# Openings of the two cross-attention layers in a four-block transformer: constants before statistics, parts split and stored half by half

## The chip, the cores and the metric

One core of a Trainium2 chip. The metric is the device time of one execution in microseconds, lower is better; a kernel's time is the median of several executions. Times inside an execution come from the hardware profiler and count from the start of its span.

## The reference, cut

`x` is 8 sequences of 512 tokens with 256 features, and `ctx` is a second input of the same shape. Four residual blocks follow one another; each normalises `x`, attends to `ctx` and then runs a feed-forward part. The two attention layers that the change is about are the conditioned cross-attentions of blocks 0 and 2, L0x and L2x (16 heads of 16 features):

```python
q, k, v = split(query @ Wq.T + bq), split(ctx @ Wk.T + bk), split(ctx @ Wv.T + bv)
scores = einsum('bhqd,bhkd->bhqk', q, k)
scores = (scores * tau[:, :, None, None] + delta[:, None, None, :]) / sqrt(16)
x = x + merge(softmax(scores) @ v) @ Wo.T + bo          # query = layernorm(x)
...
x = x + L0_xcond(layernorm(x), ctx, ctx, tau, delta)    # L0x
x = x + L0_ffn(layernorm(x))                            # L0f, quantised gated
x = x + L1_xcond(ctx, layernorm(x), lens, p_t)          # L1x, windowed
x = x + L1_ffn(layernorm(x))                            # L1f, 16 experts, top 2
x = x + L2_xcond(layernorm(x), ctx, ctx, tau, delta)    # L2x
x = x + L2_ffn(layernorm(x), g_info)                    # L2f, grouped self-attention
x = x + L3_xcond(ctx, layernorm(x), lens, p_t)          # L3x, windowed
x = x + L3_ffn(layernorm(x))                            # L3f, 8 experts, top 1
```

## The kernel before, in words

All of `x` stays in SBUF in the tile `X` (8 batches of 4 tiles of 128 tokens). The eight layers run one after the other, each as a method per engine (`sync`, `tensor`, `vector`, `scalar`, `gpsimd`) whose instructions stand in program order; engines meet at semaphores alone, so the order in which a method is written is the order of the work. One class, `Attention`, makes L0x, L2x and, with `grouped` set, L2f. L2x has a `prior`: the output of L1f must first be gathered row by row for each batch (GpSimd's indirect DMAs, line 2163) and added to `X` (VectorE, line 2174).

**One batch.** VectorE computes the statistics of layernorm (lines 159 to 168), GpSimd the power that turns a variance into `rstd` (line 211), VectorE applies both (line 201). TensorE transposes the result (job `xt`, line 652), ScalarE copies it out (line 779). TensorE projects queries (`q`, line 660), keys (`k`, the same line) and values (`v`, line 667), two jobs of each, one for each half `r` of the features. ScalarE takes a query or key half out of PSUM (line 789): the rounded bf16 part, and the whole in f32 in `qf` or `kf`. So that the scores have f32 precision from bf16 products, each is split into three bf16 parts that sum to it, in `QP` and `KP`: two more roundings, three subtractions for a half. VectorE splits the keys of batch 0 (line 894 on), GpSimd everything else (lines 814, 816, 820). SP stores the parts in DRAM (line 460) and loads them back as stacks (lines 471 and 474): in `QS` and `KS` a head's parts lie above one another on the partitions, so that one product forms all the part products.

**Edge rows.** From partition 96 on (`BIASROW`) the stacks carry rows for the bias `delta`, split into three parts `dP` by VectorE (lines 887 to 891) and stored and loaded by SP (lines 449 and 482), and for the row maxima (line 487). They are set first: VectorE fills the edge of `QS` with ones (in `clear`, line 956) and scales it by a column of `rowc` (line 959); ScalarE fills the edge of `KS` (line 706). The tile `nmS` takes the negated maxima. The two tiles of values, `V`, are zeroed and get a column of ones in each head (lines 878 to 883); only then does VectorE raise `ready`, on which ScalarE waits before its first copy.

**Maxima and loop.** Ahead of the loop TensorE forms the first 32 score tiles of batch 0 (heads 0 to 7, line 574), whose maxima VectorE takes (line 981). The loop over batches, heads and query tiles then forms scores (line 604), exponentials on ScalarE (line 752), products with the values (line 620) and the maxima of the heads to come. The jobs of later batches are spread over the loop by the table `SIDE`. Those of batches 0 and 1 (`HEAD`) all run before the first maximum:

```python
for b in range(2):
    for kind, r in self.HEAD[2 * g:]:
        self.side_tensor(pe, kind, b, r)
```

Before an exponential ScalarE waits for the score tile (line 751) and, twice in a head, for the values products that free its place in the ring (line 749).

**SP at the start.** It issues five loads of constants, all of `X` (4.2 MB) the first of them (line 2841), then the weights that L0x needs at once (line 421), the context of batch 0 (line 429) and the late weights (lines 435, 438). VectorE, TensorE and ScalarE wait for the constants and for the weights of line 421 (`w_in`), and L2f's `clear` waits for the late ones (`late_in`).

## Time and profile before

| | us |
|---|---|
| median of 3 runs | 3699.12 |
| lowest, highest | 3695.24, 3707.69 |
| the profiled execution | 3694.9 |
| its span | 3693.1 |
| TensorE busy | 3005.1 (81%) |
| VectorE busy | 2176.9 (59%) |
| ScalarE busy | 1654.8 (45%) |
| GpSimd busy | 741.5 (20%) |

The mean granted clock of TensorE is 0.894 of full speed. The span is what the profiler saw of one execution, and the profiled execution's own time is 1.8 us longer. Busy shares are averages over eight layers with different limits. L0x opens in the first 113 us, where line 751's first exponential stands, L2x from some 1552 us on, and L2f from 2210 us on, when SP issues their loads.

### The profile page before, as it was taken

How to read it: one execution, taken by the hardware profiler on the slowest of the kernel's cores; microseconds unless marked ns; L12 is line 12 of the kernel's file. 1: busy time of each engine (PE TensorE's matmuls, PEld its weight loads, DVE VectorE, ACT ScalarE, POOL GpSimd, SP SyncE). 2: the span in 40 equal slices, each digit the busy share in tenths (PEclk: the TensorE clock that was granted, in tenths of full speed). 3: DMA queues.
4: the chain of work that ended last, by engine and by line, in shares of the span. 5: the costliest groups of instructions: out<-in, count | busy, mean ns of one | idle time of the engine just before them, and what ended most of it. 6: DMA issues, size and time to landing. Idle time of an engine off the chain costs nothing.

```text
span 3693.1 us, 45811 instructions
## 1 busy us (share of the span) xinstructions
PE 3005.1 (81%) x14840; PEld 1578.2 (43%) x14841; DVE 2176.9 (59%) x4708; ACT 1654.8 (45%) x3038; POOL 741.5 (20%) x984
## 2 busy tenths in 40 slices
PE   5999997791876777559999983589999887798998
PEld 2334332440765545323333323434344336665555
DVE  6777775679443755467787744376666644552223
ACT  2766664467311123236666651346666551221221
POOL 3232210000010543252432101211212101003003
PEclk8999999896877579869999996789999997799999
DMA  4322221013012223343323200122222201322113
GB/s 126 90 76 76 82 70 35 1 63 108 1 49 82 92 85 97 98 102 92 90 79 99 69 24 30 55 76 74 85 59 68 62 10 53 119 88 75 39 40 107
DMA packets 179391, 260.72 MB, mean 71 GB/s; under 512 B 26666, under 2 KB 145747, under 8 KB 178547
## 3 DMA queue, kind: packets, MB, share of 16 engines
q1 hardware_dynamic: 165618, 221.37, 19.9%
q0 software_dynamic: 13568, 36.72, 3.3%
q8 instruction: 117, 1.92, 0.2%
q14 instruction: 88, 0.71, 0.1%
HBM read 169.81 MB, written 87.39 MB: 70 GB/s over the span
## 4 chain that ended last, share of the span: by engine, by line
PE 65%; DVE 14%; ACT 9%; issue 5%; POOL 4%; DMA 2%; SPq 1%; ACTq 0%; DVEq 0%; POOLq 0%
PE psB L620 9%; PE psS L604 8%; PE psB L574 6%; PE psS L2508 4%; PE psB L660 3%; ACT arena L752 3%; DVE arena L981 3%; PE psS L2014 2%; DVE arena L1765 2%; PE psB L2529 2%; PE psS L1259 2%; PE psS L660 2%; PE psS L1541 2%; PE psS L574 1%; ACT arena L789 1%
## 5 line engine op out<-in xcount | busy, mean ns | idle before, releaser
L752 ACT ACTIVATE arena<-psS 128x512 f32<-128x512 f32 x1536 | 875.0, 600 | 602.6 <-PE psS L604 599.2
L981 DVE TENSOR_REDUCE arena<-psB 128x1 f32<-128x512 f32 x1196 | 794.1, 685 | 320.7 <-PE psB L574 311.3
L604 PE MATMUL psS<-arena 103*128 103x512 bf16 x1536 | 592.3, 388 | 39.0 <-ACT arena L752 35.9
L574 PE MATMUL psB<-arena 101*128 101x512 bf16 x1196 | 480.4, 403 | 74.2 <-ACT arena L742 42.2
L620 PE MATMUL psB<-arena 128*32 128x512 f32 x3072 | 414.8, 613 | 4.9 <-ACT arena L752 4.9
L981 DVE TENSOR_REDUCE arena<-psS 128x1 f32<-128x512 f32 x340 | 232.9, 685 | 79.9 <-PE psS L574 77.4
L574 PEld LDWEIGHTS psB<-arena 101*128 101x128 bf16 x1196 | 117.7, 99 | 350.2 <-DVE arena L981 206.1
L604 PEld LDWEIGHTS psS<-arena 103*128 103x128 bf16 x1536 | 150.4, 99 | 234.0 <-ACT arena L752 148.8
L814 POOL TENSOR_TENSOR arena<-arena 128x256 bf16<-128x256 f32 x180 | 112.5, 657 | 583.6 <-ACT arena L789 552.1
L211 POOL TENSOR_TENSOR rstd<-lnA,nhalf 128x4 f32<-128x4 f32 x48 | 49.1, 1022 | 841.8 <-DVE lnA L168 605.0
L2508 PE MATMUL psS<-arena 128*128 x312 | 146.2, 612 | 22.2 <-ACT arena L2606 21.9
L574 PE MATMUL psS<-arena 101*128 101x512 bf16 x340 | 135.7, 399 | 19.7 <-DMA arena<-scr_d 11.0
L1765 DVE TENSOR_REDUCE arena<-arena 128x1 f32<-128x1024 f32 x96 | 116.0, 1211 | 45.2 <-ACT arena L1638 44.2
L2758 DVE TENSOR_TENSOR arena<-arena,psS 128x512 f32<-128x512 f32 x39 | 26.8, 688 | 190.9 <-ACT arena L2614 190.9
L660 PE MATMUL psB<-xnT,arena 128*128 128x512 f32 x168 | 89.8, 661 | 58.5 <-ACT xnT L779 37.8
L620 PEld LDWEIGHTS psB<-arena 128*32 128x32 f32 x3072 | 61.5, 108 | 145.8 <-issue 139.1
L2014 PE MATMUL psS<-arena 128*128 x320 | 92.5, 413 | 31.4 <-issue 30.1
L1608 PE MATMUL psS<-arena 128*128 128x256 f32 x192 | 44.4, 395 | 89.8 <-DVE arena L1832 89.8
L816 POOL TENSOR_TENSOR arena<-arena 128x256 f32<-128x256 f32 x180 | 114.0, 664 | 0.0
L829 POOL TENSOR_TENSOR arena<-arena 128x256 f32<-128x256 f32 x96 | 58.1, 637 | 277.4 <-PE psS L628 182.2
L820 POOL TENSOR_TENSOR arena<-arena 128x256 bf16<-128x256 f32 x180 | 112.1, 654 | 3.5
L2143 POOL DMA_INDIRECT arena<-scr_r,arena x80 | 75.9, 948 | 137.7 <-PE psB L2005 130.6
(525 smaller groups left out, 5220.0 us busy)
## 6 DMA issues: line engine op xcount, KB each, us to landing
scr_q<-arena SPq DMA_DIRECT2D x48, 384.0 KB, 2.9
scr_k<-arena SPq DMA_DIRECT2D x48, 384.0 KB, 4.0
arena<-scr_q SPq DMA_DIRECT2D x96, 192.0 KB, 2.9
arena<-scr_q SPq DMA_DIRECT2D x288, 64.0 KB, 2.8
arena<-scr_k SPq DMA_DIRECT2D x96, 192.0 KB, 3.2
arena<-scr_k SPq DMA_DIRECT2D x288, 64.0 KB, 2.9
scr_y<-arena SPq DMA_DIRECT2D x119, 128.0 KB, 1.7
arena<-in_ctxT SPq DMA_DIRECT2D x16, 512.0 KB, 3.9
```

The costliest lines, as they stand in the source:

```text
L574: pe.matmul(self.MB[m % len(self.MB)], self.QS[0:MAXROW, h, t * P:(t + 1) * P], self.KS[0:MAXROW, h, :], start=True, stop=True).then_inc(s ...
L604: pe.matmul(psS[:, n % self.NB, :], self.KS[0:self.USED, h, k * P:(k + 1) * P], self.QS[0:self.USED, h, :], start=True, stop=True).then_in ...
L620: ins = pe.matmul(psB[HP * j:HP * j + HP, 2, :], self.V[b % 2][:, k, h * VH:h * VH + HP], self.ring[:, self.slot[b * HT + i, j, k], :], st ...
L660: ins = pe.matmul(to, w[:, k, r * P:(r + 1) * P], x[:, k, :], start=(k == 0), stop=(k == KD - 1))
L752: a.activation(self.ring[:, self.slot[at], :], psS[:, n % self.NB, :], ACT.Exp).then_inc(self.s_exp, 1)
L814: q.tensor_tensor(to[1][:, k, c], f32[:, k, c], to[0][:, k, c], ALU.subtract)
L816: ins = q.tensor_tensor(f32[:, k, c], f32[:, k, c], to[0][:, k, c], ALU.subtract)
L820: ins = q.tensor_tensor(to[2][:, k, c], f32[:, k, c], to[1][:, k, c], ALU.subtract)
L981: v.tensor_reduce(self.nm[:, t, h:h + 1], self.MB[m % len(self.MB)], AXX, ALU.max, negate=True).then_inc(self.a_max, 1)
L1765: return v.tensor_reduce(self.mc[:, col, i:i + 1], src, AXX, ALU.max, apply_absolute_value=True)
L2014: ins = pe.matmul(psS[:, q % 2, 0:2 * I1], self.xgT[q % 2][:, k * P:(k + 1) * P], self.gu[:, bass.ds(e * KD + k, 1), :].rearrange("p a f - ...
L2508: ins = pe.matmul(self.banks(i)[:, c, :], self.xgT[i % 2][:, k * P:(k + 1) * P], w[:, bass.ds(e * KD + (KD + k), 1), :].rearrange("p a f - ...
```

## The change

It rewrites the openings of L0x and L2x, and three smaller things with them. In the diff `g` is 0 for these two layers, `self.prior` is set for L2x alone, and `KD` is 2.

- *Loads.* The identity goes first and `X` of batch 0 alone after it; the other 28 tiles of `X` are issued in L0x behind the late weights, with a semaphore of their own, `x_io`.
- *Constants.* In L0x GpSimd fills the edge of `QS`, `nmS` and `V` at the start. In L2x VectorE fills `QS` and `nmS` ahead of the gathered rows, and GpSimd fills `V` behind its first two gathers and the first `rstd`. The edge of `QS` is filled as 4096 words of 32 bits, two bf16 ones in each. A new function, `edge_rows`, makes the edge of `KS` on VectorE by scaling that of `QS`; ScalarE's fill of line 706 is gone from L0x and L2x. `ready` no longer waits for `V`.
- *Order on VectorE.* The scaled columns and the delta parts come before the statistics of batch 0.
- *Halves.* VectorE splits key half 0, query half 0 and key half 1 of batch 0 (`first_parts`), GpSimd splits query half 1. SP stores each as it is ready and loads the stacks of heads 0 to 7 from the first halves.
- *Batch 1.* Its jobs stand between the 32 first maxima (`SECOND`).
- *Elsewhere.* L2f's `clear` no longer waits for the late weights ahead of its fills, and fills the edge of `QS` as words; the part of `clear` that prepares the output bias is now `out_bias`. An exponential's second wait (line 749) is gone.

```diff
+            FIRST = ("xt", 0), ("xt", 1), ("q", 0), ("q", 1), ("k", 0), ("k", 1), ("v", 0), ("v", 1)
+            SECOND = {(0, 0, 1): ("xt", 1, 0), (0, 0, 3): ("xt", 1, 1), (0, 1, 2): ("q", 1, 0), (0, 2, 1): ("q", 1, 1),
+                      (0, 3, 0): ("k", 1, 0), (0, 3, 3): ("k", 1, 1), (1, 0, 3): ("rows", 0, 0), (1, 1, 2): ("v", 1, 0),
+                      (1, 2, 2): ("v", 1, 1)}
...
-                    mine |= {"d_p": 1, "d_scr": 16}
+                    mine |= {"d_p": 1, "d_scr": 16, "k_p": B + 2, "rest": 2 * B + 1 + (not self.prior), "ready": 1 if self.prior else 2}
...
                 else:
+                    if not self.prior:
+                        sp.dma_start(X[:, T:, :], A["x"].rearrange("b (t p) d -> p (b t) d", p=P)[:, T:, :]
+                                     ).then_inc(x_io, 16)
                     sp.wait_ge(self.d_p, base["d_p"] + 1)
                     sp.dma_start(scr_d, self.dP).then_inc(self.d_scr, 16)
...
+                        sp.wait_ge(wrote, at + b * 32 + (32 if g or b or t else 16))
...
                     sp.wait_ge(self.d_scr, base["d_scr"] + 16)
-                sp.wait_ge(self.edges, base["edges"] + 2)
-                stacks(0, 0)
+                    sp.wait_ge(self.k_p, base["k_p"] + 1)
+                    sp.dma_start(scr_k[0], self.KP[:, 0]).then_inc(self.k_scr, 16)
+                    sp.wait_ge(self.edges, base["edges"] + 1)
+                    stacks(0, 0, "k")
+                    stacks(0, 1, "k")
+                    context(1)
+                    sp.wait_ge(self.k_p, base["k_p"] + 2)
+                    sp.dma_start(scr_q[0], self.QP[:, 0]).then_inc(self.q_scr, 16)
+                    stacks(0, 0, "q")
+                    stacks(0, 1, "q")
+                    sp.wait_ge(self.k_p, base["k_p"] + 3)
+                    sp.dma_start(scr_k[1], self.KP[:, 1]).then_inc(self.k_scr, 16)
+                    sp.wait_ge(self.q_p, base["q_p"] + 1)
+                    sp.dma_start(scr_q[1], self.QP[:, 1]).then_inc(self.q_scr, 16)
+                    for u in range(2):
+                        sp.wait_ge(self.st_in[u], base["st_in"] + self.N_ST)
+                        sp.wait_ge(self.row_in[u], base["row_in"] + self.N_ROW)
+                    stacks(0, 2)
+                    stacks(0, 3)
+                    max_rows(0, 0)
...
-                pe.wait_ge(self.edges, base["edges"] + 2)
                     for j in range(HJ):
                         for q in range(T):
                             self.maxima(pe, 0, i, j, q)
-                        if i == 1 and j == 1:
+                            if not g and (i, j, q) in self.SECOND:
+                                self.side_tensor(pe, *self.SECOND[i, j, q])
...
-                    a.wait_ge(self.ready, base["ready"] + 1)
+                    a.wait_ge(self.ready, base["ready"] + (1 if self.prior else 2))
+                if not g:
+                    for kind, r in self.FIRST:
+                        self.side_scalar(a, kind, 0, r)
+                    for job in self.SECOND.values():
+                        self.side_scalar(a, *job)
...
-                if k == 0 or k == 2:
-                    last = max(self.freed[at], self.freed[at[0], at[1], k + 1])
-                    if last:
-                        a.wait_ge(self.o_ps, self.base["o_ps"] + last)
                 a.wait_ge(self.s_ps, self.base["s_ps"] + n + 1)
                 a.activation(self.ring[:, self.slot[at], :], psS[:, n % self.NB, :], ACT.Exp).then_inc(self.s_exp, 1)
...
-                def parts(b, kind):
+                fills = 0 if self.grouped else 2 if self.prior else 3
...
                 if not self.grouped:
-                    for b in range(2):
-                        if self.prior:
-                            self.prior.gather(q, b)
+                    if self.prior:
+                        self.prior.gather(q, 0)
+                        self.prior.gather(q, 1)
+                    else:
+                        q.memset(self.QS[BIASROW:P].bitcast(F32), BF16_ONES).then_inc(self.rest, 1)
+                        q.wait_ge(self.rest, base["rest"] + 1)
+                        q.memset(self.nmS, 0.0).then_inc(self.ready, 1)
+                        self.clear_values(q)
+                    self.norm.gpsimd(q, 0)
+                    if self.prior:
+                        self.clear_values(q)
+                    q.wait_ge(self.rest, base["rest"] + fills - 1)
+                    for V in self.V:
+                        ins = q.memset(V[:, :, 0:H * VH].rearrange("p t (h e) -> p t h e", e=VH)[:, :, :, DH:DH + 1], 1.0)
+                    ins.then_inc(self.rest, 1)
+                    self.norm.gpsimd(q, 1)
+                    q.wait_ge(self.rest, base["rest"] + fills)
+                else:
+                    q.wait_ge(self.ready, base["ready"] + 1)
...
-                    parts(b, "q")
+                    if b == 0 and not self.grouped:
+                        parts(0, "q", range(1, KD))
+                    else:
+                        parts(b, "q")
                     if b:
...
-                    self.added(v, 0)
-                    self.norm.stats(v, ch, 0)
+                    if self.prior:
+                        v.memset(self.QS[edge].bitcast(F32), BF16_ONES)
+                        ch.link(v.memset(self.nmS, 0.0))
                     ch.link(v.tensor_scalar(self.tauq, cols[:, 0:B], DH ** -0.5, None, ALU.mult))
...
+                    if self.prior:
+                        self.edge_rows(v, edge)
+                    self.added(v, 0)
+                    self.norm.stats(v, ch, 0)
+                    self.norm.apply(v, 0)
+                    if not self.prior:
+                        v.wait_ge(self.ready, base["ready"] + 2)
+                        self.edge_rows(v, edge)
+                    self.first_parts(v, ch, "k", 0)
+                    self.added(v, 1)
+                    if not self.prior:
+                        v.wait_ge(x_io, 16)
+                    self.norm.stats(v, ch, 1)
+                    self.first_parts(v, ch, "q", 0)
+                    self.first_parts(v, ch, "k", 1)
+                    v.wait_ge(self.side_ps, self.at["xt", 0, 1][0])
+                    self.norm.apply(v, 1)
+                    self.out_bias(v, ch)
...
+            def clear_values(self, q):
+                for V in self.V:
+                    ins = q.memset(V, 0.0)
+                ins.then_inc(self.rest, 1)
...
+            def edge_rows(self, v, edge):
+                v.tensor_scalar(self.KS[edge], self.QS[edge], self.rowc[edge, 1:2], None, ALU.mult)
+                v.tensor_scalar(self.QS[edge], self.QS[edge], self.rowc[edge, 0:1], None, ALU.mult).then_inc(self.edges, 1)
...
+            def first_parts(self, v, ch, kind, r):
+                f32, to, at = (self.qf, self.QP, self.Q_AT) if kind == "q" else (self.kf, self.KP, self.K_AT)
+                f32, to = f32[:, r, :], [to[:, r, k, :] for k in at]
+                v.wait_ge(self.side_a, self.at[kind, 0, r][1])
+                v.tensor_tensor(to[1], f32, to[0], ALU.subtract)
+                ch.link(v.tensor_tensor(f32, f32, to[0], ALU.subtract))
+                v.tensor_tensor(to[2], f32, to[1], ALU.subtract).then_inc(self.k_p, 1)
...
             def clear(self, v, ch, edge):
+                v.memset(self.nmS, 0.0)
+                for V in self.V:
+                    ch.link(v.memset(V, 0.0))
+                    v.memset(V[:, :, 0:H * VH].rearrange("p t (h e) -> p t h e", e=VH)[:, :, :, DH:DH + 1], 1.0)
+                v.memset(self.QX[edge], 1.0)
+                v.memset(self.one2, 1.0)
+                ch.link(v.memset(self.QS[edge].bitcast(F32), BF16_ONES))
+                ch.link(v.tensor_scalar(self.QX[edge], self.QX[edge], self.rowc[edge, 0:1], None, ALU.mult))
+                v.tensor_scalar(self.QS[edge], self.QS[edge], self.rowc[edge, 0:1], None, ALU.mult).then_inc(self.edges, 1)
+                self.out_bias(v, ch)
...
+            def out_bias(self, v, ch):
                 v.wait_ge(self.late_in, self.base["late_in"] + self.N_L)
-                v.memset(self.nmS, 0.0)
                 v.memset(self.one3, 1.0)
-                if self.grouped:
-                    for V in self.V:
-                        ch.link(v.memset(V, 0.0))
-                        v.memset(V[:, :, 0:H * VH].rearrange("p t (h e) -> p t h e", e=VH)[:, :, :, DH:DH + 1], 1.0)
-                    v.memset(self.QX[edge], 1.0)
-                    v.memset(self.one2, 1.0)
-                ch.link(v.memset(self.QS[edge], 1.0))
-                if self.grouped:
-                    ch.link(v.tensor_scalar(self.QX[edge], self.QX[edge], self.rowc[edge, 0:1], None, ALU.mult))
-                v.tensor_scalar(self.QS[edge], self.QS[edge], self.rowc[edge, 0:1], None, ALU.mult).then_inc(self.edges, 1)
...
         @block.sync
         def _(sp):
             xv = A["x"].rearrange("b (t p) d -> p (b t) d", p=P)
-            for to, src in ((X[:], xv), (ident[:], A["ident"]), (iota[:], A["iota"]),
+            for to, src in ((ident[:], A["ident"]), (X[:, 0:T, :], xv[:, 0:T, :]), (iota[:], A["iota"]),
                             (cols[:], A["cols"]), (lens[:], A["lens"])):
                 sp.dma_start(to, src).then_inc(consts_in, 16)
```

SP, from the first wait of its opening in L0x. A row is a line, an operation and its tiles (`arena` is where the layers' own tiles lie, `scr_k`, `scr_q` and `scr_d` are in DRAM). Before:

```order
L449 DMA scr_d<-arena 8x1536
L460 DMA scr_q<-arena 128x1536 x2
L460 DMA scr_k<-arena 128x1536 x2
L429 DMA arena<-in_ctxT 128x1024
L471 DMA arena<-scr_q 48x4x512
L474 DMA arena<-scr_q 16x4x512 x3
L471 DMA arena<-scr_k 48x4x512
L474 DMA arena<-scr_k 16x4x512 x3
L482 DMA arena<-scr_d 3x4x512
```

And now, to the last stack of queries that a first maximum needs:

```order
L460 DMA X<-in_x 128x28x256
L463 DMA scr_d<-arena 8x1536
L526 DMA scr_k<-arena 128x1536
L489 DMA arena<-scr_k 48x4x512
L492 DMA arena<-scr_k 16x4x512 x3
L500 DMA arena<-scr_d 3x4x512
L489 DMA arena<-scr_k 48x4x512
L492 DMA arena<-scr_k 16x4x512 x3
L500 DMA arena<-scr_d 3x4x512
L440 DMA arena<-in_ctxT 128x1024
L532 DMA scr_q<-arena 128x1536
L489 DMA arena<-scr_q 48x4x512
```

Before, all four stores of parts stood ahead of the first stack. Now one store of keys does, and the ten stack loads and the context of batch 1 stand ahead of the store of query half 0.

TensorE, the first maxima of L0x (line 574 before, 616 now). Before:

```order
L667 MATMUL psB<-arena 128x256 x4
L667 MATMUL psS<-arena 128x256 x4
L574 MATMUL psB<-arena 128x512 x2
L574 MATMUL psS<-arena 128x512
L574 MATMUL psB<-arena 128x512 x2
```

And now:

```order
L616 MATMUL psB<-arena 128x512 x2
L694 MATMUL psB<-ident,xn 128x128 x4
L616 MATMUL psS<-arena 128x512
L616 MATMUL psB<-arena 128x512
L694 MATMUL psS<-ident,xn 128x128 x4
L616 MATMUL psB<-arena 128x512
L616 MATMUL psS<-arena 128x512
L616 MATMUL psB<-arena 128x512
L702 MATMUL psB<-xnT,arena 128x512 x2
```

Transposes (line 694) and projections (line 702) of batch 1 stood ahead of all maxima and now stand between them.

VectorE, the opening of L2x behind the last instruction of L1f. Before:

```order
L2264 TENSOR_TENSOR arena<-arena 128x128
L2174 SCALAR_TENSOR_TENSOR X<-arena,X 128x256 x8
L159 BN_STATS bst<-X 128x6 x4
L162 TENSOR_TENSOR lnA<-bst 128x4
L163 TENSOR_TENSOR lnA<-bst 128x4
L164 TENSOR_TENSOR lnA<-bst 128x4
```

And now:

```order
L938 MEMSET arena 32x4096
L939 MEMSET arena 128x256
L940 TENSOR_SCALAR arena<-cols 128x8
L942 TENSOR_SCALAR arena<-arena 128x2 x8
L944 TENSOR_SCALAR arena<-arena 8x512
L945 CAST arena<-arena 8x512
L946 TENSOR_TENSOR arena<-arena 8x512
L947 TENSOR_TENSOR arena<-arena 8x512
L948 TENSOR_TENSOR arena<-arena 8x512
L1022 TENSOR_SCALAR arena<-arena 32x8192
L1023 TENSOR_SCALAR arena<-arena 32x8192
L2265 SCALAR_TENSOR_TENSOR X<-arena,X 128x256 x8
```

The fills, the columns, the delta parts and the two scalings of the edge now stand ahead of the add of batch 0 (line 2174 before, 2265 now).

## Rows read from the trace of the kernel before

**Rows 1.** Windows: stretch, us, busy (count) by engine, PEclk, DMA share, GB/s

```profile
65.40:85.40 20.00, 16.82 (x37) 3.59 (x35) 19.43 (x34) 1.16 (x2) 11.99 (x21) 0.62 0.19 40
```

**Rows 2.** VectorE timeline, L0x: start, us, line, operation, count [idle before <-releaser]

```profile
18.19 1.41 DVE L159 BATCH_NORM_STATS2 bst<-X 128x6 f32<-128x256 f32 x4 [0.26 <-DMA arena<-in_L0x_wk]
...
20.62 1.16 DVE L875 TENSOR_SCALAR arena<-arena 128x2 f32<-128x2 f32 x8
21.82 1.38 DVE L201 TENSOR_SCALAR xn<-X,lnA,rstd 128x256 f32<-128x256 f32 x4
...
31.57 0.68 DVE L891 TENSOR_TENSOR arena<-arena 8x512 bf16<-8x512 f32 x1
...
42.08 1.48 DVE L894 TENSOR_TENSOR arena<-arena 128x1024 bf16<-128x1024 f32 x1 [9.83 <-ACT arena L789]
...
55.79 2.36 DVE L959 TENSOR_SCALAR arena<-arena 32x8192 bf16<-32x8192 bf16 x1
```

**Rows 3.** Timeline, SP's issues, opening of L0x

```profile
1.25 8.30 SPq L2841 DMA_DIRECT2D ident<-in_ident  x1
...
13.33 0.36 SPq L421 DMA_DIRECT2D arena<-in_L0x_wk  x1
```

**Rows 4.** Timeline, ScalarE, opening of L0x

```profile
28.45 1.28 ACT L779 ACT_TABLE_LOAD   x1 [28.45 <-DVE arena L883]
...
38.98 1.27 ACT L789 ACTIVATE arena<-psB,arena 128x512 bf16<-128x512 f32 x2 [0.27 <-PE psB L660]
44.85 7.11 ACT L706 ACTIVATE arena<-ident,arena 32x8192 bf16<-32x8192 f32 x1
```

**Rows 5.** Timeline, TensorE, opening of L0x

```profile
30.96 3.75 PE L660 MATMUL psB<-xnT,arena 128*128 128x512 f32 x4 [5.67 <-ACT xnT L779]
...
56.71 1.88 PE L660 MATMUL psS<-xnT,arena 128*128 128x512 f32 x4
...
65.84 0.38 PE L574 MATMUL psS<-arena 101*128 101x512 bf16 x1
...
89.24 0.58 PE L574 MATMUL psS<-arena 101*128 101x512 bf16 x1 [4.41 <-DMA arena<-scr_d]
```

**Rows 6.** Timeline, TensorE, opening of L2x

```profile
1592.05 3.75 PE L660 MATMUL psB<-xnT,arena 128*128 128x512 f32 x4 [16.82 <-ACT xnT L779]
```

**Rows 7.** Timeline, VectorE, opening of L2x and just before its loop

```profile
1564.67 3.38 DVE L2174 SCALAR_TENSOR_TENSOR X<-arena,X 128x256 f32<-128x256 f32 x8 [19.08 <-DMA arena<-scr_y,arena]
...
1653.89 3.38 DVE L2174 SCALAR_TENSOR_TENSOR X<-arena,X 128x256 f32<-128x256 f32 x8 [7.10 <-DMA arena<-scr_y,arena]
```

**Rows 8.** Timeline, TensorE, opening of L2f

```profile
2246.62 1.94 PE L218 MATMUL psB<-ident,arena 128*128 128x128 f32 x8 [39.58 <-DVE arena L201]
```

**Rows 9.** DMA issues, whole span: out<-in, count, KB each, us to landing

```profile
arena<-in_L1x_wa SPq DMA_DIRECT2D x1, 256.0 KB, 2.7
```

**Rows 10.** DMA issues, 30 to 62 us

```profile
scr_q<-arena SPq DMA_DIRECT2D x2, 384.0 KB, 2.6
```

**Rows 11.** Timeline, VectorE, opening of L2f

```profile
2218.19 0.27 DVE L948 MEMSET arena<- 128x256 uint32 x1 [10.43 <-DMA arena<-in_L2f_wo]
...
2224.05 6.88 DVE L956 MEMSET arena<- 32x8192 bf16 x1 [1.75 <-issue]
```

**Rows 12.** Timeline, GpSimd, opening of L2x

```profile
1620.34 2.83 POOL L814 TENSOR_TENSOR arena<-arena 128x256 bf16<-128x256 f32 x4 [8.47 <-ACT arena L789]
...
1638.06 1.01 POOL L2163 DMA_INDIRECT arena<-scr_y,arena  x1 [0.16 <-issue]
```

**Rows 13.** Timeline, SP's issues, openings of L2x and of L2f

```profile
1552.76 0.34 SPq L421 DMA_DIRECT2D arena<-in_L2x_wk  x1
...
2210.84 0.45 SPq L421 DMA_DIRECT2D arena<-in_L2f_wk  x1
```

**Rows 14.** Source view, line 751: ns of one, from first to last

```profile
L751 ACTq EVENT_SEMAPHORE  x732: 17/17/17, 113.3 to 3031.1; - x183
```

**Rows 15.** Waits, TensorE, 130:640: line <- releaser: us, count, longest

```profile
PE psS L604 <- ACT arena L752: 15.0, 42, 0.7
```

More of the change, by code:

```diff
@@ L528, in tensor @@
                     self.groups_tensor(pe)
-                for b in range(2):
-                    for kind, r in self.HEAD[2 * g:]:
+                if not g:
+                    for kind, r in self.FIRST:
+                        self.side_tensor(pe, kind, 0, r)
+                for b in range(2 * g):
+                    for kind, r in self.HEAD[2:]:
                         self.side_tensor(pe, kind, b, r)
-                    if g and b == 0:
+                    if b == 0:
                         self.extremes_tensor(pe)
@@ L699, in scalar @@
                 else:
-                    a.wait_ge(self.ready, base["ready"] + 1)
-                for b in range(2):
-                    for kind, r in self.HEAD[2 * g:]:
+                    a.wait_ge(self.ready, base["ready"] + (1 if self.prior else 2))
+                if not g:
+                    for kind, r in self.FIRST:
+                        self.side_scalar(a, kind, 0, r)
+                    for job in self.SECOND.values():
+                        self.side_scalar(a, *job)
+                for b in range(2 * g):
+                    for kind, r in self.HEAD[2:]:
                         self.side_scalar(a, kind, b, r)
@@ L805, in gpsimd, with parts @@
                         self.norm1.gpsimd(q, b)
-                def parts(b, kind):
+                fills = 0 if self.grouped else 2 if self.prior else 3
+                def parts(b, kind, of=range(KD)):
                     f32, to, at, done = ((self.qf, self.QP, self.Q_AT, self.q_p) if kind == "q" else
@@ L817, in parts @@
                     ins.then_inc(self.rest, 1)
-                    q.wait_ge(self.rest, base["rest"] + max(b * 2 - 1, 0) + (kind == "k") + 1)
+                    q.wait_ge(self.rest, base["rest"] + max(b * 2 - 1, 0) + (kind == "k") + 1 + fills)
                     for k, c in cuts:
```

89 lines of the change are left out of this document (42 added, 47 removed).

## The prediction

> **What bounds the kernel now.** I read the busy time by stretch first ([rows 1] is the stretch of the first maxima, where TensorE works 16.8 of 20 us at a granted clock of 0.62, a mix of its two levels, 1.2 and 2.4 GHz) and then, engine by engine, the timeline of the three places where an attention layer opens. Inside the batch loops TensorE hardly rests; the time that this change can touch lies in the openings. Each opening is one chain. In L0x the loads release VectorE [rows 2], because the big X load keeps the SP queue from issuing anything for 8.30 us [rows 3]. ScalarE then stands idle until the fills of both V buffers are through, 28.45 us [rows 4]. TensorE projects from 30.96, and the queries' and keys' parts are stored and reloaded as stacks only after the row that VectorE finishes at 58.15 [rows 2]. The maxima follow at 65.8. The scores begin behind the maximum at 89.24, which had waited 4.41 us for a stack [rows 5]. L2x repeats this with a gather ahead of each batch: TensorE waits 16.82 us before its first projection [rows 6], and VectorE waits 7.10 us for the gather of batch 2 just before the loop [rows 7]. In L2f TensorE sits idle for 39.58 us until VectorE has cleared its tiles and normalised batch 0 [rows 8].
>
> I call M0 the moment when the first maximum can start.
>
> **L0x, up to M0.** Issues stand 0.47 us apart (eight between the ident load's end and the wk load [rows 3]). With the big load gone from the front, wk is the eleventh issue: 0.75 + 10 x 0.47 = 5.45, and 2.7 us to land [rows 9] gives 8.2, against 17.9 now. VectorE now does the column work (1.16 plus two small operations, 1.5) and the delta parts (five operations of at most 0.68, I take 3.0) first [rows 2]: 12.7. Statistics, rstd and apply took 5.0 with the column work under the rstd (18.19 to 23.20 [rows 2]), so 4.9 without it: 17.6, against 23.2. The first transposes end 1.2 later, 18.9. From there table load, two copies and the start of the projection took 2.5 (28.45 to 30.96 [rows 4, 5]): 21.4. So 9.6 us are won at the projection, since ScalarE no longer waits for V fills.
>
> Key half 0 leaves PSUM 9.3 after the projection starts (38.98 + 1.27 against 30.96 [rows 4, 5]): 30.7. Half a subtraction triple is some 2.4 (the whole one starts with 1.48 for 1024 columns [rows 2]): 33.1. One store takes 2.6 [rows 10]: 35.7. Ten stack issues at some 0.43 each and the context load's 0.9 bring SP to 40.9. In between VectorE has done the batch 1 statistics and query half 0, ready by 38, so the store of queries goes out at 40.9. It queues behind the 512 KB context, so I give it 3.9: 44.8. Four issues and a landing of 2.3 follow: **M0 = 48.9**. The ScalarE fill of KS, 7.11 us [rows 4], goes; two VectorE scalings of 2.36 [rows 2] take its place between 17.6 and 22.3, and VectorE is idle then, until 30.7. The remaining X load (3.67 MB) lands near 24, nine us before the first store queues behind it.
>
> **From M0 to the first score.** TensorE now has the batch 1 work between the maxima: 32 maxima at 0.38, four query and key products at 1.88 [rows 5], two value products of the same size, and transposes, some 25.5 us at the higher clock. VectorE needs only 0.6 per maximum and is covered, except in the last five. I add 2 for a slow start after TensorE's pause and 3 for that tail: 30.5. Scores at 79.4 against 89.24: **9.8 us**. The four stacks for the loop are issued by M0 + 11 and are no longer behind the row-maximum transfer, so the 4.41 wait goes.
>
> **The fills on GpSimd (L0x).** No row shows a memset of any size there. Its cost per element lies between that of VectorE's fill, (6.88 + 1.75) / 8192 = 1.05 ns [rows 11], and GpSimd's own subtraction, 2.83 us for four times 256 columns, 2.8 ns [rows 12]. For 4096 + 512 + 2 x 1148 elements that is 7 to 19 us from about 1.0. The rstd needs GpSimd at 15.0, so the delay is 0 to 5. I take 0, since the nearest row by kind is a fill, with no input to read.
>
> **L2x.** The wk load is issued at 1552.76 [rows 13] and lands near 1555.8. VectorE then fills QS (4096 words, 4.3), nmS, columns, delta parts and the two scalings: 13.8, until 1569.6, when the gather of batch 0 has long landed (1564.67 [rows 7]): 4.9 us late. Add and normalise: 1577.9, against 1573.1. GpSimd is no obstacle, its two gathers are issued by 1571.1. But ScalarE no longer waits for V fills, and the projection starts near 1580.6 against 1592.05 [rows 6]. By the same steps as in L0x (with the add of batch 1, 3.4, ahead of query half 0) M0 is near 1607.6, some 18 us earlier than now.
>
> Little of this is kept. GpSimd must split batch 1, spread its values and only then gather batch 2, and VectorE adds batch 2 before the loop. Batch 1's queries leave PSUM at M0 + 13, 1620.6. GpSimd starts that work at 1620.34 today [rows 12]. So the gather starts at 1638 as now; its eight issues end at 1648, and I give it 3 us to land instead of 6, as the stack loads no longer run beside it. VectorE resumes near 1654.4 against 1657.3: **2.9 us**, between -3 and 4.
>
> **L2f.** Its clearing no longer waits for the late loads (2218.19 [rows 11]) but for wk, issued at 2210.84 [rows 13], so 2213.6: 4.6. QS is filled as 4096 words instead of 8192 halves. The row reads 6.88, but 1.75 of idle time with no releaser stands before it [rows 11]; I count both, so half is 4.3. Everything up to TensorE's first transposes follows VectorE [rows 8]: **8.9 us**. The Trainium skill (VectorE: DVE Perf Modes, Zero memsets can be issued as uint32) says that a memset takes one cycle per element of any type; at its 0.96 GHz 8192 elements would be an estimated 8.5 us, which agrees with row plus idle and not with the row alone. By the row alone the term would be 3.4 and the sum 0.9 smaller.
>
> **Exponentials.** The second wait of an exponential goes, 732 instructions of 17 ns [rows 14]: 0 if all are hidden, 12.4 if none is. TensorE waits for an exponential 42 times in L0x's loop [rows 15]; with three such layers 126 x 0.017 = **2.1**.
>
> **Sum.** 9.8 + 2.9 + 8.9 + 2.1 = 23.7 off the profiled execution's 3694.9: 3671.2. That execution is 4.2 below the median of the three runs, 3699.1; carrying half of this I forecast **3673**. The smallest difference that counts here is 0.3%, 11 us.
>
> **Rivals.**
> 1. *GpSimd's long fills hold VectorE back in L0x.* For it: they run from 1 to as late as 20 us, across VectorE's constants, columns and delta parts, and the rstd may come 5 late. Against it: GpSimd's work in the trace is in short pieces, and no row shows a long one beside VectorE. With 3 us of held operations and the late rstd L0x keeps 1.8: 15.7 in sum, 3681. The Trainium skill (SBUF — State Buffer, Who interferes with whom) says that casts and tensor_scalar in the two-port modes share a port pair with GpSimd, and that whoever is first keeps it for the whole instruction. No row here shows this with a long fill. Chance 0.18.
> 2. *Slower: TensorE stays at its lower clock between M0 and the first score.* For it: it idles some 15 us before M0, and during the maxima of today's kernel the clock fell to the lower level [rows 1]. Against it: there it had 0.2 us of pause after each maximum, and now long products fill these. At the lower level the phase is 32 x 0.61 + 6 x 3.75 (3.75 is the first projection's row [rows 5]) + 2.8 = 44.8. L0x then ends 4.5 later than now. In L2x the values of batch 1 leave PSUM at M0 + 42, so the gather starts at 1652 and VectorE resumes at 1668.4, 11.1 later. With L2f and the exponentials: 4.6 slower, 3699.5 (or 3701.6 with the carried half). The gain is gone when the phase is some 12 us longer than 30.5. Chance 0.07.
> 3. *The saved waits are worth more*, 6 instead of 2.1, since ScalarE often trails TensorE by little, and the gather lands at once: 3668. Chance 0.07.
> 4. *The change does not do what it says in L0x*: the rest of X still stands ahead of the first store, M0 is 10 later and L0x gives nothing: 3683. It would take a landing after 43; I count on 24. Chance 0.04.
>
> **Numbers.** My forecast has 0.64. The range goes from the best of each term (11, 4, 9.5 and 5, so 3665, less 3 for the run) to rival 1 with a slow gather (9 in sum, 3686, plus the offset and spread): 3662 to 3694. Faster by over 0.3%: my case, rival 3, more than half of rival 1 and some of 4, 0.81; within 0.3%: 0.15, with half of rival 2; slower: 0.04.
>
> **What would show it.** Right: VectorE's columns near 8, projections near 21 and 1581, the first maxima near 49 and 1608, scores near 79; in L2x a long wait of VectorE for the gather right before the loop, which starts near 1638 less what L0x won; VectorE's statistics in L2f some 9 us sooner after the layer starts. Wrong: a memset row of GpSimd over 8 us with VectorE idle beside it, a granted clock near 0.5 through the maxima, or a gather that starts earlier in L2x (then more is won there than I think).

## The result, and the profile after

The changed kernel takes 3656.11 us (median of four runs, 3651.47 to 3659.19) against 3703.07 for the kernel before (four runs, 3695.24 to 3707.69). The ratio is 0.9877, with an interval from 0.9862 to 0.9892, or 47 us. The forecast was 3673 with a range from 3662 to 3694: the direction was right, the gain was nearly twice as large, and the time lies under the range. The profiled execution took 3651.5 with a span of 3649.5, 43.6 less than the span before.

The 43.6, by stages, all from the two profiled executions. Each number is the start of one instruction in the trace before, less the start of the same one after, less what had been won up to there:

| stretch | forecast | measured |
|---|---|---|
| start to the first maximum of L0x (M0) | 16.5 | 17.4 |
| M0 to the first score of L0x | -6.7 | -0.4 |
| loop of L0x | 0.7 | 2.7 |
| layers without a change, up to L2x's loads | 0 | 1.8 |
| opening of L2x, to the first score behind the add of batch 2 | 2.9 | 4.2 |
| loop of L2x | 0.7 | 13.8 |
| opening of L2f to the first score | 8.9 | 5.2 |
| loop of L2f | 0.7 | -3.4 |
| behind it | 0 | 2.4 |

The forecast's 2.1 for the exponentials stands here in three equal parts. Two rows are far off: M0 to the first score by 6.3, and the loop of L2x by 13.1; together they make up nearly all of the 19.9 between the sum of 23.7 and the 43.6. What made the 1.8 and the 2.4 in stretches without a change is not shown.

**Opening of L0x.** From the timeline after, TensorE:

```profile
21.28 3.67 PE L702 MATMUL psB<-xnT,arena 128*128 128x512 f32 x4 [1.76 <-ACT xnT L821]
...
48.06 1.01 PE L616 MATMUL psB<-arena 101*128 101x512 bf16 x2 [14.42 <-DMA arena<-scr_q]
...
54.19 0.38 PE L616 MATMUL psB<-arena 101*128 101x512 bf16 x1
54.41 0.38 PE L616 MATMUL psS<-arena 101*128 101x512 bf16 x1
54.63 0.38 PE L616 MATMUL psB<-arena 101*128 101x512 bf16 x1
54.84 1.88 PE L702 MATMUL psS<-xnT,arena 128*128 128x512 f32 x4
56.56 0.38 PE L616 MATMUL psB<-arena 101*128 101x512 bf16 x1
...
72.71 0.38 PE L646 MATMUL psS<-arena 103*128 103x512 bf16 x1
```

The projection starts at 21.28 (forecast 21.4, before 30.96 [rows 5]) and the first maximum at 48.06 (forecast 48.9). The chain ahead of it went as worked out: VectorE's columns from 8.5, key half 0 split from 29.80, its store issued at 31.92, the first stack of queries issued at 44.11. The first score comes at 72.71, where I had 79.4. In a group of three, maxima start 0.22 apart, and three of them with a projection take 2.37.

GpSimd's fills in L0x, which rival 1 feared to last until some 20 us, are over at 7.0, but for the columns of ones (0.30 at 15.99); the longest, the edge of `QS`, is the first of these rows of GpSimd's timeline:

```profile
0.96 3.51 POOL L883 MEMSET arena<- 32x4096 f32 x1 [0.52 <-DVE nhalf L2950]
...
1554.76 2.04 POOL L1017 MEMSET arena<- 128x1148 f32 x2
...
1616.72 1.02 POOL L2254 DMA_INDIRECT arena<-scr_y,arena  x1 [0.16 <-issue]
```

**L2x.** VectorE and TensorE in the same timeline:

```profile
1554.83 3.17 DVE L203 TENSOR_SCALAR xn<-X,lnA,rstd 128x256 f32<-128x256 f32 x4 [1.17 <-POOL rstd L213]
...
1628.31 3.38 DVE L2265 SCALAR_TENSOR_TENSOR X<-arena,X 128x256 f32<-128x256 f32 x8 [12.31 <-DMA arena<-scr_y,arena]
...
1632.47 0.61 PE L616 MATMUL psS<-arena 101*128 101x512 bf16 x1 [15.95 <-DVE arena L1072]
```

L2x's loads were issued 21.4 earlier than before (1531.36 for wk against 1552.76 [rows 13]). The gather of batch 2 starts at 1616.72, which is 1638.1 in the time of before, and that was the forecast's 1638. The eight issues end at 1647.9 in that time (forecast 1648), and VectorE resumes 1.8 later, where I had 3. VectorE now waits 12.31 us for it where it waited 7.10 [rows 7], as foreseen, and TensorE stands still for 15.95. The first row shows a small thing that was not foreseen: four applications of the norm took 3.17 us instead of 1.38 [rows 2], beside GpSimd's fill of `V`.

**L2f.** VectorE, then TensorE:

```profile
2174.57 0.27 DVE L1036 MEMSET arena<- 128x256 uint32 x1 [6.26 <-DMA arena<-in_L2f_wk]
...
2179.44 3.47 DVE L1042 MEMSET arena<- 32x4096 f32 x1 [0.89 <-issue]
...
2198.81 1.94 PE L220 MATMUL psB<-ident,arena 128*128 128x128 f32 x8 [31.23 <-DVE arena L203]
...
2205.26 5.60 PE L1125 MATMUL psS<-arena 128*128 128x256 f32 x16
...
2219.90 5.11 PE L1125 MATMUL psS<-arena 128*128 128x256 f32 x16
```

The first transposes come 47.8 earlier than in [rows 8], of which 39.4 were won before: 8.4, where I had 8.9. The fill of 4096 words took 3.47 with 0.89 of idle time ahead of it, half of both numbers of [rows 11]; so the idle time shrank with the row, as the forecast took it. The Trainium skill (VectorE: DVE Perf Modes, Zero memsets can be issued as uint32) says that a memset takes one cycle per element whatever its type. The trace agrees: half the elements took half of row plus idle, 4.36 instead of 8.63. Behind the transposes 3.2 of the 8.4 are given back. The products of line 1125 take 5.60 and 5.11 at a granted clock of 0.63 and 0.69, where the same ones before took 4.50 and 4.55 at 0.80 and 0.78; over the first four groups that is 2.1. TensorE's last wait before the first score, for a load from `scr_g`, is 2.32 instead of 1.37, which is most of the rest.

**Loop of L2x.** 13.8 us were won where nothing but the exponentials' wait was changed. Two places of the timeline of before, VectorE and GpSimd together:

```profile
1702.67 0.95 POOL L2163 DMA_INDIRECT arena<-scr_y,arena  x1 [0.30 <-issue]
1703.65 2.41 POOL L814 TENSOR_TENSOR arena<-arena 128x256 bf16<-128x256 f32 x4
1703.73 4.14 DVE L993 TENSOR_TENSOR arena<-arena 128x16 bf16<-128x16 f32 x1
...
1774.16 2.41 POOL L814 TENSOR_TENSOR arena<-arena 128x256 bf16<-128x256 f32 x4
1774.87 4.11 DVE L992 CAST arena<-arena 128x16 bf16<-128x16 f32 x1
```

And the second of them after:

```profile
1742.81 2.41 POOL L858 TENSOR_TENSOR arena<-arena 128x256 bf16<-128x256 f32 x4
...
1743.52 0.61 DVE L1083 CAST arena<-arena 128x16 bf16<-128x16 f32 x1
```

Lines 992 and 993 round the row maxima of a batch, 16 columns, some 0.2 us. Four times in L2x's loop before, they took over 4 us, until GpSimd had run through seven or eight of its splits. I call such an operation held. TensorE waits for these maxima (1.97 and 0.97 us behind the first), and from the first of them on the granted clock was 0.85 over 22.5 us, where the same stretch after had 1.00 and took 17.2. The windows view, before and then after; behind the length of the stretch stand the busy times of five engines, and behind them the granted clock:

```profile
1703.20:1725.70 22.50, 19.17 (x89) 7.71 (x89) 17.42 (x27) 11.09 (x21) 7.69 (x13) 0.85 0.28 55
```

```profile
1677.50:1694.70 17.20, 16.43 (x90) 7.01 (x90) 15.02 (x27) 10.91 (x21) 8.13 (x13) 1.00 0.34 74
```

After, none is held for more than 1.2. The prediction has nothing of this: by busy time these lines are among the cheapest, and only a line's longest instruction shows the hold.

### The profile page after: what moved, and what is told of

It reads as the page before. It is cut to its first block, busy times and chain, and to the rows that moved or that the text cites. A ratio compares the mean times of both kernels' runs of the same rounds, so it can differ in the third digit from the quotient of the medians.

```text
span 3649.5 us, 45076 instructions
## 1 busy us (share of the span) xinstructions
PE 2984.2 (82%) x14840; PEld 1571.8 (43%) x14841; DVE 2163.1 (59%) x4712; ACT 1640.5 (45%) x3036; POOL 745.2 (20%) x982
## 4 chain that ended last, share of the span: by engine, by line
PE 67%; DVE 14%; ACT 8%; issue 4%; POOL 4%; DMA 2%; SPq 1%; DVEq 0%; POOLq 0%; ACTq 0%
PE psB L662 9%; PE psS L646 8%; PE psB L616 7%; PE psS L2599 4%; PE psB L702 3%; ACT arena L794 3%; PE psS L2105 2%; DVE arena L1072 2%; DVE arena L1856 2%; PE psB L2620 2%; PE psS L1350 2%; PE psS L1632 2%; PE psS L616 2%; PE psS L702 2%; ACT arena L831 2%
## 5 line engine op out<-in xcount | busy, mean ns | idle before, releaser
L616 PE MATMUL psS<-arena 101*128 101x512 bf16 x340 | 132.4, 390 | 19.9 <-DVE arena L1072 19.7
L702 PE MATMUL psB<-xnT,arena 128*128 128x512 f32 x168 | 87.8, 649 | 23.3 <-DMA xnT<-scr_t 19.9
```

The source lines that it names most:

```text
L616: pe.matmul(self.MB[m % len(self.MB)], self.QS[0:MAXROW, h, t * P:(t + 1) * P], self.KS[0:MAXROW, h, :], start=True, stop=True).then_inc(s ...
L702: ins = pe.matmul(to, w[:, k, r * P:(r + 1) * P], x[:, k, :], start=(k == 0), stop=(k == KD - 1))
```

## The experiments

Loop times are from the first score to the last, in L2x from the first score behind the add of batch 2, by the profiled executions; medians are over all runs, those of before in the same comparison in brackets. The expectations count loops to the end of the last score or a little beyond, so up to 0.8 longer, and their 538.2 and 539.6 are L2x's loop from its very first score, the wait for batch 2 included.

| kernel | L0x | L2x | L2f | held over 4 us | median |
|---|---|---|---|---|---|
| before | 524.3 | 532.9 | 602.3 | 4 | 3703.1 |
| changed | 521.6 | 519.1 | 605.7 | 0 | 3656.1 (3703.1) |
| changed, waits back | 524.3 | 534.7 | 612.2 | 4 | 3676.2 (3703.1) |
| before, no waits | 521.3 | 525.6 | 605.2 | 1 | 3687.9 (3703.1) |
| before, splits first | 524.2 | 521.5 | 609.4 | 0 | 3694.5 (3705.8) |
| before, both | 521.3 | 520.0 | 605.8 | 0 | 3680.8 (3701.9) |
| before, 1 fill | 523.0 | 525.6 | 609.5 | 2 | 3701.4 (3702.7) |
| before, 4 fills | 524.4 | 533.5 | 607.3 | 4 | 3707.0 (3702.7) |

The four runs that are not in this table bear it out in L2x: before with L2f alone changed has the four held operations again and a loop of 533.1; the three further versions of the changed kernel have none over 1.2, and loops of 518.5 to 519.7.

**The waits put back, and taken out alone.** In the changed kernel the lines return (`+`); in the kernel before they go.

```diff
+                if k == 0 or k == 2:
+                    last = max(self.freed[at], self.freed[at[0], at[1], k + 1])
+                    if last:
+                        a.wait_ge(self.o_ps, self.base["o_ps"] + last)
                 a.wait_ge(self.s_ps, self.base["s_ps"] + n + 1)
```

> The changed kernel with one thing undone: the exponentials' second wait is back. Theory A: the wait is worth 2.5 to 3 us in each of the three attention loops, since the changed kernel runs each loop that much faster in even small steps; the time rises by some 8 us, L0x's loop from first to last score from 522.0 back to 524.7. The four operations of VectorE of 4.1 us that stand in L2x's loop before (each at the row maxima of a batch, beside GpSimd's splits) do not come back. Rival B: without the waits ScalarE runs earlier and so these four operations are missing; with the waits they return, L2x's loop costs 10.8 more, and the time rises by some 18. Rival C: my prediction's 2.1 holds, and the loops stay at 522.0 and 538.2.

> The kernel before with the exponentials' second wait taken out and nothing else. Theory A: some 8 us faster than before, L0x's loop 522.0 instead of 524.7, and the four held operations of VectorE in L2x stay at 4.1 us each. Rival B: the held operations vanish too, some 18 faster, L2x's loop from 539.6 to 526 counted from the first score behind the add of batch 2. Rival C: 2 faster.

With the waits back the median is 20.1 higher, 17 by the ratios (ratio to before 0.9924, 0.9910 to 0.9938), and all four held operations are there again; without them the kernel before is 15.2 faster (ratio 0.9959, 0.9948 to 0.9971) and one is left. So rival B came nearest in both: the waits are worth far more than 2.1, and most of the holds go with them. The smooth part of theory A is right as well, 2.7 to 3 in L0x's loop. The source view of the two rounding lines (shortest, median and longest instruction in ns), first with the waits back, then before without them:

```profile
L1087 DVE CAST arena<-arena x96: 174/255/4054, 63.0 to 2990.7; 128x16 bf16<-128x16 f32 x96
L1088 DVE TENSOR_TENSOR arena<-arena x96: 174/176/4130, 63.7 to 2990.9; 128x16 bf16<-128x16 f32 x96
```

```profile
L988 DVE CAST arena<-arena x96: 174/195/631, 75.0 to 2996.1; 128x16 bf16<-128x16 f32 x96
L989 DVE TENSOR_TENSOR arena<-arena x96: 174/176/4131, 75.3 to 2996.3; 128x16 bf16<-128x16 f32 x96
```

**Holds without touching the waits.**

```diff
                     parts(b + 2, "q")
+                    parts(b + 2, "k")
                     if self.prior and b + 4 < B:
                         self.prior.gather(q, b + 4)
-                    parts(b + 2, "k")
```

> The kernel before with one move on GpSimd in L2x's loop: the gather for a later batch stands behind the splits of the keys instead of between the splits of queries and of keys; the exponentials' waits stay. Theory: the four VectorE operations of 4.1 us are held by GpSimd's splits of the keys, which run back to back just when VectorE rounds the row maxima, because the gather's 10 us push them there. Without the gather ahead of them they come at another time, as in the last two batches of the loop, which have no gather and no hold: the four rows go, L2x's loop falls from 533.7 by some 10 us, and the waits' own 2.7 us a loop stay. Rival: the holds belong to the exponentials' waits, not to GpSimd's place; then four rows over 4 us remain and the time does not change.

All four are gone, L2x's loop falls by 11.4, L0x's stays, and the median falls by 11.4 (ratio 0.9970, 0.9960 to 0.9981). Counted by score, the kernel before falls behind this run in L2x's loop in four places alone, by 5.8, 1.9, 1.8 and 1.8 us, and these hold the four operations. So the holds cost 11 us, half of them the first, where the clock fell, and they go with a move on GpSimd's queue while the waits stay. VectorE and GpSimd in this run, at the place of the first hold:

```profile
1701.60 2.42 POOL L814 TENSOR_TENSOR arena<-arena 128x256 bf16<-128x256 f32 x4 [8.56 <-ACT arena L789]
1702.78 0.66 DVE L992 CAST arena<-arena 128x16 bf16<-128x16 f32 x1
1703.48 0.56 DVE L993 TENSOR_TENSOR arena<-arena 128x16 bf16<-128x16 f32 x1
```

So meeting the splits does not by itself hold a rounding. In the kernel before 94 other roundings overlap splits, and none takes over 0.67. Every held one, in every run that has any, begins within 0.9 us of the start of a run of splits (or of the fills put ahead of them below) that follows directly on a gather's issues. The roundings that meet splits elsewhere begin 1.0 us or more behind the run's start, so no run separates the gather from the place near the start.

**Both.** The two edits together.

> The kernel before with both earlier single changes: the gather behind the splits of the keys (which took away the four held operations and 11 us) and no second wait of an exponential. What the waits cost by themselves, without the holds, is the difference to the run with the move alone. Theory: 0.3 us for each batch of 64 exponentials in each of the three loops, 2.7 in L0x, 2.7 in L2x and as much or more in L2f, so 8 in sum: some 3686, with L2x's loop near 519. Rival: the waits' 15 us of the run without them were nearly all holds, so they add my prediction's 2 at most here: 3692 or more.

The median is 3680.8, and against before the ratio is 0.9938 (0.9922 to 0.9953) where the move alone gave 0.9970: the waits by themselves cost some 12 us (5 to 19, as two comparisons go into it), with 2.9, 1.5 and 3.6 in the three loops of the profiled executions. The remaining 4 would lie in stretches that have no such wait, and whether they are due to the waits stays open. The rival, 2 at most, falls.

**A delay of GpSimd's splits** in L2x's loop before, by one fill of four columns (and by four of them):

```diff
                         self.prior.gather(q, b + 4)
+                        for k in range(1):
+                            q.memset(pad[:, 1 * b + k, :], 0.0)
                     parts(b + 2, "k")
```

> The kernel before with one tiny fill (4 columns of a tile that nobody reads) put on GpSimd between the gather and the splits of the keys in L2x's loop; the waits stay. It delays the splits by the length of one such fill, about 0.1 us. Theory: whether VectorE is held depends on where its operation falls against the splits to within a tenth of a us (held at 0.08 and at 0.71 to 0.77 us behind the first split's start, free at 0.64, 0.53 and 1.19), so that most of the four rows over 4 us go and L2x's loop falls from 533.7 by 6 to 11. Rival: the hold depends on the order of the operations alone, and all four rows stay.

> The same with four such fills, some 0.4 us. Theory: VectorE's first operation of the four then stands ahead of the splits, the others 0.3 to 0.4 behind the start of the first split: none is held for long, and the loop falls by 10 to 11. Rival: any operation that meets a run of back-to-back splits is held to the end of the run, so the last three rows stay over 4 us.

One fill delayed the splits by 0.03 us, less than I had thought, and the first two of the four were no longer held (1.2 and 0.7 us); the loop fell by 7.3, near the 5.8 and 1.9 that these two cost above. Four fills delayed them by some 0.12, and all four were held. So both theories fall in part: a shift of tens of nanoseconds can free a rounding, but the place against the first split alone does not decide: a rounding 0.64 behind it was free without the waits and held with four fills, and at 0.71 one was held before and one was free after. What decides is open. The median shows nothing of the 7.3. In the profiled execution L2f's loop was 609.5 instead of 602.3; whether the other executions freed the same two no trace shows.

**The gather early.** In the changed kernel, on GpSimd in L2x:

```diff
                     if b:
                         parts(b, "k")
+                    elif self.prior:
+                        self.prior.gather(q, 2)
                     spread_values(b)
                 if self.prior:
-                    for b in (2, 3):
-                        self.prior.gather(q, b)
+                    self.prior.gather(q, 3)
```

> The changed kernel with one move in L2x on GpSimd: the gather of batch 2 is issued ahead of spreading the values of batch 0, so ahead of the splits of batch 1 (it needs only that VectorE has added batch 0). Theory: TensorE's pause of 15.95 us in front of L2x's scores is VectorE waiting 12.31 us for this gather and nothing else; with the gather landed near 1596 the wait goes, the pause shrinks to about 4, and the kernel is 12 us faster. Rival: the splits of batch 1 come later instead, the stack loads of the loop are late by up to the gather's 10 us, and less than 4 us are won.

The median is 3642.5, 13.6 less than the changed kernel and the lowest of all (ratio to before 0.9838, 0.9822 to 0.9853). The theory holds: the gather starts at 1587.86, VectorE adds without waiting, and TensorE's pause is 3.54. The row of TensorE's timeline:

```profile
1624.12 0.61 PE L616 MATMUL psS<-arena 101*128 101x512 bf16 x1 [3.54 <-DVE arena L1073]
```

**Batch 1 ahead of the maxima.** In the changed kernel:

```diff
-            FIRST = ("xt", 0), ("xt", 1), ("q", 0), ("q", 1), ("k", 0), ("k", 1), ("v", 0), ("v", 1)
...
+            FIRST = [(kind, b, r) for b in range(2) for kind in ("xt", "q", "k", "v") for r in range(2)]
+            SECOND = {(1, 0, 3): ("rows", 0, 0)}
...
```

> The changed kernel with the work of batch 1 on TensorE and ScalarE ahead of all first maxima again, in L0x and L2x. Theory: in L0x the maxima start at 56 instead of 48 and then run at VectorE's 0.6 us each, so the first score comes at 75.5 instead of 72.7, 3 later; in L2x GpSimd gets batch 1's queries 8 us earlier, gathers batch 2 that much earlier, and the loop goes on 7 to 8 us earlier; together 4 to 5 faster. Rival, the prediction's reckoning: the phase with interleaved work takes 30 us because TensorE is its limit, so taking the work out leaves the first score of L0x at 72.7 or earlier.

The median is 3663.7, 7.6 above the changed kernel, barely clear of the noise (ratio 0.9899, 0.9884 to 0.9915, where the changed kernel has 0.9877, 0.9862 to 0.9892). It is not faster, and the first score of L0x is later by 9 and not by 3, so both the theory and its rival fall. TensorE's timeline in L0x:

```profile
45.03 3.75 PE L700 MATMUL psB<-xnT,arena 128*128 128x512 f32 x4 [0.77 <-ACT xnT L819]
...
53.74 3.50 PE L700 MATMUL psB<-arena 128*128 128x512 f32 x4 [2.57 <-ACT arena L829]
...
62.26 0.60 PE L614 MATMUL psB<-arena 101*128 101x512 bf16 x2
...
81.72 0.63 PE L644 MATMUL psS<-arena 103*128 103x512 bf16 x1
```

Batch 1 runs at the lower clock after a pause of 8.17 (a granted clock of 0.50, and 3.75 for a projection instead of 1.88) and waits 2.57 in between, so the maxima start at 62.3 and not 56, and the first score comes 9.0 later. From the maxima to the score it is 19.5 us without batch 1's work and 24.65 with it: between the maxima that work costs 5 us, ahead of them it puts the maxima off by 14. In L2x the gather of batch 2 starts 4.5 sooner behind the layer's loads, not 7 to 8, and the first score behind its add comes 2.7 sooner.

**The context behind the queries.** On top of the early gather:

```diff
-                    context(1)
                     sp.wait_ge(self.k_p, base["k_p"] + 2)
...
                     stacks(0, 1, "q")
+                    context(1)
```

> The version with the early gather of batch 2, and on SP in L0x and L2x the 512 KB context of batch 1 behind the stacks of the first queries instead of ahead of their store. Theory: the store of query half 0 took 5.1 us from issue to the first stack behind the context, the store of key half 0 alone 2.4; without the context ahead the maxima start 3 us earlier in L0x and in L2x, and both first scores follow: 6 us faster than the early gather alone, some 3636. Rival: the context then comes late for batch 1's keys, which TensorE forms between the maxima, and the 3 us are given back there.

The median is 3644.0, no different from the early gather alone. In L0x it is 14.1 us from the store of the first keys to M0, where the early gather alone had 16.7, but to the first score 40.5 instead of 41.5: most of it is given back, in a phase with a granted clock of 0.87 instead of 0.91. The rival's reason does not show: TensorE waits for no context between the maxima, but one product of the values takes 3.58 instead of 1.89, at a granted clock of 0.53. What lowered the clock there stays open.

**L2f alone**, in the kernel before: the fills ahead of the wait for the late loads, and the words.

```diff
+                if not self.grouped:
+                    v.wait_ge(self.late_in, self.base["late_in"] + self.N_L)
...
+                if self.grouped:
+                    ch.link(v.memset(self.QS[edge].bitcast(F32), float(np.array([0x3F803F80], np.uint32).view(np.float32)[0])))
```

> The kernel before with L2f's clearing alone changed: no wait for the late loads ahead of its fills, and the edge of the queries' stack filled as 4096 words. Theory: VectorE's statistics of batch 0 come 8.4 us earlier after the layer's loads, as in the changed kernel; of this 6 to 8 reach the first maxima, and the kernel is 5 to 9 us faster, unless the clock of the loop behind it takes some back, as it did in the changed kernel. Rival: most of the 4.4 us of the half fill is hidden by work of other engines, and less than 4 us are won.

The ratio is 0.9981 (0.9971 to 0.9990), 4 to 11 us. The first transposes come 8.4 earlier, the first score 5.1, as in the changed kernel. By the transposes the half fill is not hidden; the rival's total, under 4 us, lies just at the edge of the interval.

## Why the prediction was wrong

- **L0x up to M0**, 16.5 forecast, 17.4 measured: right, with each step within 2 us. Rivals 1 and 4 did not occur in L0x. What rival 1 describes did occur in L2x, where the norm beside a fill lost 1.8. One reading of the prediction is wrong but entered no sum: only the reload of the parts waited until 58.15; their stores went out from 49.02 on.
- **From M0 to the first score**, 30.5 forecast, 24.65 measured: the mechanism was right and the term too large. I charged each maximum 0.38, its duration in [rows 5]; such products overlap and start 0.22 apart, so 32 of them hold TensorE for 7 us and not 12, which is 5.2 of the 5.9. Rival 2 did not occur: the granted clock was 0.92, in this row of the windows view after:

```profile
48.00:72.70 24.70, 21.96 (x77) 11.28 (x78) 20.24 (x33) 8.34 (x13) 14.26 (x24) 0.92 0.53 136
```

- **L2x's opening**, 2.9 forecast, 4.2 measured: right, with the gather as the wait that is left. The early gather shows it.
- **L2f**, 8.9 forecast, 8.4 measured at the first transposes. That all of it would last was wrong: 5.2 reached the first score.
- **Exponentials**, 2.1 forecast, 15 to 20 measured by taking the waits out of before and putting them back into the changed kernel: this is the step that failed, and with it the premise that what this change can touch lies in the openings. I priced a wait at its own 17 ns [rows 14] and counted only those for which TensorE was seen to wait for an exponential [rows 15]. The waits view over 480 us of L0x's loop, before and after:

```profile
PE psS L604 <- ACT arena L752: 14.4, 41, 0.7
```

```profile
PE psS L646 <- ACT arena L794: 10.2, 25, 0.6
```

16 of 41 stalls are gone, and with what became shorter 4.2 us, where the forecast had 41 times 0.017, 0.7. At the loop's end one such stall is 0.54 before and 0.47 after:

```profile
611.91 0.88 PE L604 MATMUL psS<-arena 103*128 103x512 bf16 x2 [0.54 <-ACT arena L752]
```

```profile
592.29 0.88 PE L646 MATMUL psS<-arena 103*128 103x512 bf16 x2 [0.47 <-ACT arena L794]
```

Counted by score, the kernel before falls behind the one without waits evenly all through L0x's loop, by some 0.18 to 0.24 us for every 32 scores. These have 16 waits, so an estimated 11 to 15 ns for each, near its own 17: the count was wrong more than the price, since most of the waits that I took as hidden did count. At 11 ns the 732 waits of the three loops make the 8.0 us that *Both* shows there. The other part, some 11 us, is the holds, which the prediction does not have at all: without the waits VectorE's roundings stand elsewhere against GpSimd's splits, and most are free. Rival 3 had the sign of the first part and 6 us for it.
- The profiled execution of before flattered that kernel: its L2f loop took 602.3, where the five other kernels with the waits took 607 to 612. That goes the way of the difference between 47, by the medians, and 43.6, by the profiled executions, and of the -3.4 for L2f's loop in the first table.

## What to carry to other kernels

Where two engines run nearly level, as ScalarE and TensorE do in these loops, price every wait on the one and not only those at which the other is seen to stand: 244 in a loop cost 3 us where 42 were counted. Before forecasting, list each line's longest instruction beside its median: one of 4.1 us in a line of 0.2 is time that any shift of the schedule may free or bring back. Where an indirect gather is waited for, look first at what stands ahead of it on its own queue.

## What was not expected of the hardware

A rounding of 16 columns on VectorE was held for 4.0 to 4.9 us beside GpSimd's `tensor_tensor` splits of 0.6 us each, and only near the start of splits that follow directly on a gather. The Trainium skill (SBUF — State Buffer, Who interferes with whom) says that on VectorE a cast in a two-port mode contends with GpSimd, that whoever issues first then keeps the shared ports for the whole instruction, and that an operation with two inputs in SBUF contends with a GpSimd instruction that reads SBUF. The traces agree on which operations are held, a cast and a `tensor_tensor`, while VectorE's reductions out of PSUM kept their 0.68 beside the same splits; that this cast ran in a two-port mode no run shows, and the hold lasted over seven or eight splits, not one. A `memset` of four columns of GpSimd shows 0.13 us in the trace and delayed the next instruction by 0.03.
